# The first chunk's slots in another order: mixer norm and transposes ahead of the MLP, int4 unpacking on VectorE

## The diff under test

On TensorE, in slots 1 to 9, the transposes of the mixer's normalised tokens to features stand ahead of the MLP's first matmuls instead of between them. On ScalarE the mixer's normalisation follows straight after the MLP's, and `mixer_input` (the SiLU that gives `y`) comes ahead of `win_out`. The dequantisation of the weight tile (int to float, scale and offset) leaves ScalarE for VectorE, where it stands with the unpacking of the nibbles early in the slot; so does `weight_lo`. GpSimd adds the sparse correction right behind the mixer's root, and in all slots the root for the next MLP comes before `carry`. The amount of work is the same.

```diff
--- before.py
+++ after.py
@@ -458,6 +458,12 @@
                 nc.gpsimd.tensor_tensor(state[:, l, st, 1:2], turned[:, 0, 1:2], turned[:, 1, 0:1],
                                         ALU.subtract).then_inc(state_ready, 1)
 
+            def add_ortho(w):
+
+                pool.wait_ge(deq_ready, w + 1)
+                pool.wait_ge(w_loaded[w % 2], 32 * (w // 2 + 1))
+                nc.gpsimd.tensor_tensor(w_nat[w % 2], w_deq, w_nat[w % 2], ALU.add).then_inc(w_ready, 1)
+
             power_steps = [0]
 
             def square(lev):
@@ -527,6 +533,8 @@
                     square(lev)
                 if m is not None:
                     root(0, m)
+                if w is not None and w > 0:
+                    add_ortho(w)
                 if n >= 0:
                     for f in fr[2:] if n == 0 else fr[:1]:
                         for q in after(f):
@@ -542,14 +550,12 @@
                         double_table(lev, l)
                 if mid is not None:
                     root_w(1, mid)
-                if w is not None:
-                    pool.wait_ge(deq_ready, w + 1)
-                    pool.wait_ge(w_loaded[w % 2], 32 * (w // 2 + 1))
-                    nc.gpsimd.tensor_tensor(w_nat[w % 2], w_deq, w_nat[w % 2], ALU.add).then_inc(w_ready, 1)
+                if w == 0:
+                    add_ortho(w)
+                if mlp_of(n + 1) is not None:
+                    root(1, mlp_of(n + 1))
                 if m is not None and m + STAGES_PER_CHUNK < STAGES:
                     carry(m)
-                if mlp_of(n + 1) is not None:
-                    root(1, mlp_of(n + 1))
                 if n > 0:
                     for f in fr[1:]:
                         for q in after(f):
@@ -658,6 +664,8 @@
                     nc.scalar.activation(decay[:, :], small[:, 2, :], ACT.Tanh).then_inc(decay_ready, 1)
                 if c is not None:
                     normalise(1, c, n)
+                    if filling(n) and m is not None:
+                        normalise(0, m, n)
                     b, k = TURN["mlp features", c]
                     act.wait_ge(filled[b], k + 1)
                     if c > 0:
@@ -671,11 +679,12 @@
                             act.wait_ge(fin_lo_ready, final_of(n - 1) + 1)
                     nc.scalar.activation(yn[:, :], bank[b][:, :], ACT.Identity, bias=col("ln2_b", layer(c)),
                                          scale=col("ln2_w", layer(c))).then_inc(drained[b], 1)
+                if m is not None:
+                    if c is None or not filling(n):
+                        normalise(0, m, n)
+                    mixer_input(m)
                 if filling(n) and win_of(n) is not None:
                     win_out(win_of(n))
-                if m is not None:
-                    normalise(0, m, n)
-                    mixer_input(m)
                 if g is not None and not filling(n):
                     normalise(2, g, n)
                 if n <= 0:
@@ -696,12 +705,6 @@
                                              bias=col("b1", layer(c) * FT + j)).then_inc(drained[b], 1)
                         if j in (1, 2) and fr:
                             front_out(fr[0], j - 1)
-                        if j == 1 and w is not None:
-
-                            act.wait_ge(offsets_ready, w + 1)
-                            nc.scalar.activation(w_deq, offsets.rearrange("p i two -> p (i two)"), ACT.Identity,
-                                                 bias=minus_8_scales[:, w:w + 1],
-                                                 scale=col("scales", w)).then_inc(deq_ready, 1)
                 if g is not None and filling(n):
                     normalise(2, g, n)
                 if mid is not None:
@@ -909,6 +912,21 @@
                     vv.tensor_tensor(w_lo[:, at, cols], bank[b][:, :].rearrange("p (k o) -> p k o", k=KH),
                                      w_hi[:, at, cols].bitcast(fp32), ALU.subtract).then_inc(drained[b], 1)
 
+            def unpack(w):
+
+                dve.wait_ge(w_loaded[w % 2], 32 * (w // 2 + 1))
+                nib = nibbles_in[w % 2]
+                if w > 0:
+                    dve.wait_ge(w_ready, w)
+                vv.tensor_scalar(offsets[:, :, 0], nib, 15, None, ALU.bitwise_and).then_inc(offsets_ready, 1)
+                vv.tensor_scalar(offsets[:, :, 1], nib, 4, 15, ALU.logical_shift_right,
+                                 ALU.bitwise_and).then_inc(offsets_ready, 1)
+                if w == 0:
+                    dve.wait_ge(tables_shared, 1)
+                dve.wait_ge(offsets_ready, 2 * (w + 1))
+                vv.tensor_scalar(w_deq, offsets.rearrange("p i two -> p (i two)"), col("scales", w),
+                                 minus_8_scales[:, w:w + 1], ALU.mult, ALU.add).then_inc(deq_ready, 1)
+
             for n in SLOTS:
                 m, c, g, fr = mixer_of(n), mlp_of(n), final_of(n), fronts_of(n)
                 mid, bk, w = middle_of(n), back_of(n), weight_of(n)
@@ -930,6 +948,11 @@
                 if before is not None:
                     residual("back", 1, before)
                 if filling(n):
+                    if w is not None and w > 0:
+                        unpack(w)
+                    before = weight_of(n - 1)
+                    if before is not None and mid is None and n > 1:
+                        weight_lo(before)
                     for f in fr[:1]:
                         front_stats(f)
                 before = final_of(n - 1)
@@ -960,9 +983,6 @@
                                      ALU.subtract).then_inc(yn_lo_ready, 1)
                 if n == 1:
                     prep_lo(0)
-                before = weight_of(n - 1)
-                if before is not None and mid is None:
-                    weight_lo(before)
                 if mid is not None:
                     dve.wait_ge(xr_biased, mid + 1)
                     residual("Wout", 0, mid)
@@ -984,15 +1004,8 @@
                     dve.wait_ge(drained[b], k + 1)
                     vv.tensor_scalar(minus_8_scales[:, :], par[:, PAR["scales"]:PAR["scales"] + OT], -8.0, None,
                                      ALU.mult).then_inc(tables_shared, 1)
-                if w is not None:
-                    dve.wait_ge(w_loaded[w % 2], 32 * (w // 2 + 1))
-                    nib = nibbles_in[w % 2]
-                    if w > 0:
-                        dve.wait_ge(w_ready, w)
-                    vv.tensor_scalar(offsets[:, :, 0], nib, 15, None, ALU.bitwise_and)
-                    vv.tensor_scalar(offsets[:, :, 1], nib, 4, 15, ALU.logical_shift_right,
-                                     ALU.bitwise_and).then_inc(offsets_ready, 1)
-
+                if w == 0:
+                    unpack(w)
 
                 if m is not None:
                     l, st = layer(m), stream(m)
@@ -1190,6 +1203,8 @@
                     to_tokens(("final tokens", g), h[:, g % BATCH, :])
                 if filling(n) and win_of(n) is not None:
                     win(win_of(n), KH, K)
+                if m is not None and filling(n):
+                    to_features(("mixer features", m), 0, ("mixer tokens", m))
                 if bk is not None and bk > 0:
                     big(bk, 0, 0, KH)
                 if mid is not None:
@@ -1217,8 +1232,6 @@
                             mm(ps[:, :], W1_hi[:, layer(c), at], yn_hi[:, :], start=True, stop=False)
                             mm(ps[:, :], W1_lo[:, layer(c), at], yn_hi[:, :], start=False, stop=False)
                         if 0 in pieces:
-                            if m is not None and filling(n):
-                                to_features(("mixer features", m), 0, ("mixer tokens", m))
                             pe.wait_ge(yn_lo_ready, c + 1)
                         for j in pieces:
                             b, k = TURN["W1", c, j]
```

## The computation

```python
def body(h, p):                                   # four layers
    y = silu(layernorm(h, l1w, l1b))
    y = sconv(y, pr + 1j * pi, lr + 1j * li)      # linear recurrence along the sequence
    h = h + y * scl
    y = layernorm(h, l2w, l2b)
    y = silu(einsum('bld,fd->blf', y, w1) + b1_)  # MLP
    return h + einsum('blf,df->bld', y, w2) + b2_
...
h = layernorm(h, lnl_w, lnl_b);  x = x + einsum('bld,vd->blv', h, Wout) + bout
...
offs = stack([packed & 15, packed >> 4 & 15], axis=-1).reshape(OUT, IN)
w = (offs - 8.0) * scales + w_ortho
x = x + einsum('bsi,oi->bso', layernorm(x), w)
```

## Where the time went without the edit

| | us |
|---|---|
| median of 3 runs | 920.68 (920.31 to 921.03) |
| the profiled execution's own time | 924.39 |
| its span in the trace | 922.6 |

### One profiled run, no edit

One profiled execution on the slowest core, in us unless ns is written; L12 is line 12 of the kernel. 1 busy time (PEld: TensorE's weight loads), 2 busy tenths in 40 slices (PEclk: granted clock), 3 DMA queues, 4 the chain that ended last, 5 costly groups with the idle time before them and its releaser, 6 DMA issues.

```text
span 922.6 us, 11595 instructions
## 1 busy us (share of the span) xinstructions
PE 842.0 (91%) x3826; PEld 637.8 (69%) x3826; DVE 605.2 (66%) x1257; ACT 439.3 (48%) x777; POOL 359.9 (39%) x534
## 2 busy tenths in 40 slices
PE   4777777777899999999999999999999999999998
PEld 4565454555577777787777777777777777788886
DVE  6757788777867676778767675756666666334442
ACT  4655665566745454546455555545444443322111
POOL 4546667655534343434434343422222222222210
PEclk9779797888999999999999999999999999999999
DMA  7222121121102111112112111111111111121211
GB/s 275 92 69 80 57 81 58 57 90 60 45 23 73 66 69 69 68 69 70 46 69 70 69 69 46 47 46 39 50 50 47 46 46 46 47 77 61 92 69 46
DMA packets 18705, 61.07 MB, mean 66 GB/s; under 512 B 1939, under 2 KB 3030, under 8 KB 18646
## 3 DMA queue, kind: packets, MB, share of 16 engines
q1 hardware_dynamic: 18596, 60.32, 18.7%
q10 hardware_dynamic: 50, 0.01, 0.0%
HBM read 43.55 MB, written 16.78 MB: 65 GB/s over the span
## 4 chain that ended last, share of the span: by engine, by line
PE 79%; DVE 8%; ACT 8%; issue 4%; POOL 0%; DMA 0%; ACTq 0%; POOLq 0%
PE bank L1097 14%; PE bank L1099 14%; PE bank L1098 14%; PE bank L1235 9%; PE bank L1144 7%; PE bank L1091 5%; PE bank L1084 4%; PE bank L1077 4%; PE bank L1217 3%; ACT normed L577 3%; PE bank L1218 3%; PE bank L1225 2%; DVE z_last L1027 2%; DVE z L1018 1%; DVE z L1011 1%
## 5 line engine op out<-in xcount | busy, mean ns | idle before, releaser
L1097 PE MATMUL bank<-w_hi,x_hi 128*128 128x512 f32 x512 | 210.5, 411 | 1.0 <-DVE x_lo L924 1.0
L1098 PE MATMUL bank<-w_lo,x_hi 128*128 128x512 f32 x512 | 202.2, 395 | 0.0
L1099 PE MATMUL bank<-w_hi,x_lo 128*128 128x512 f32 x512 | 202.2, 395 | 0.0
L695 ACT ACTIVATE ff<-bank,par 128x512 f32<-128x512 f32 x128 | 84.4, 686 | 158.3 <-PE bank L1225 158.3
L443 POOL TENSOR_TENSOR rstd<-var,minus_half 128x4 f32<-128x4 f32 x72 | 76.9, 1068 | 204.6 <-DVE var L867 204.5
L874 DVE TENSOR_TENSOR xr<-bank,xr 128x512 f32<-128x512 f32 x128 | 86.4, 689 | 92.8 <-PE bank L1099 92.8
L426 POOL TENSOR_TENSOR rstd_w<-var_w,minus_half 128x1 f32<-128x1 f32 x64 | 48.5, 758 | 239.7 <-DVE var_w L854 238.2
L1235 PE MATMUL bank<-ff,W2T 128*128 128x512 f32 x256 | 128.8, 602 | 5.9 <-ACT ff L695 5.8
L862 DVE BATCH_NORM_STATS2 bn<-bank 128x6 f32<-128x256 f32 x144 | 54.6, 420 | 92.0 <-PE bank L1077 91.5
L1099 PEld LDWEIGHTS bank<-w_hi,x_lo 128*128 128x128 f32 x512 | 96.1, 188 | 23.7
L577 ACT ACTIVATE normed<-bank,shift,rstd 128x128 f32<-128x128 f32 x288 | 108.2, 466 | 7.1 <-POOL shift L445 7.1
(11 more groups left out here) (134 smaller groups left out, 1355.0 us busy)
## 6 DMA issues: line engine op xcount, KB each, us to landing
xr<-in_L_attn_x_dram SPq DMA_DIRECT2D x36, 512.0 KB, 4.1
out_dram<-xr SPq DMA_DIRECT2D x32, 512.0 KB, 2.9
xin<-in_L_attn_x_dram SPq DMA_DIRECT2D x26, 512.0 KB, 3.3
xr<-in_L_ffn_w_ortho_dram SPq DMA_DIRECT2D x8, 512.0 KB, 3.3
xr<-n_L_ffn_base_packed_dram SPq DMA_DIRECT2D x8, 256.0 KB, 3.6
xr<-in_L_attn_W_dram SPq DMA_DIRECT2D x1, 1024.0 KB, 5.1
z<-in_L_attn_Win_dram SPq DMA_DIRECT2D x1, 512.0 KB, 8.2
normed<-in_L_attn_Wout_dram SPq DMA_DIRECT2D x1, 512.0 KB, 6.4
```

The lines of the kernel that those rows point to most:

```text
L695: nc.scalar.activation(ff[:, j % 2, :], bank[b][:, :], ACT.Silu, bias=col("b1", layer(c) * FT + j)).then_inc(drained[b], 1)
L1097: mm(ps, hi, w_h, start=first, stop=False)
L1098: mm(ps, hi, w_l, start=False, stop=False)
L1099: return mm(ps, lo, w_h, start=False, stop=last)
```

## Expected

In slots 1 to 9 a loop through four engines sets the pace, with TensorE full behind them. Four to five slots each at +0.4 and +0.15 us add 2.5 us, giving 923.0 us, range 915.5 to 927.5.

## Timing with the edit

The kernel needs nearly the same time, 0.29% less.

| | us |
|---|---|
| before, median of 6 runs | 920.26 (919.50 to 921.03) |
| after, median of 6 runs | 917.43 (916.73 to 918.62) |
| ratio | 0.9971, 95% interval 0.9958 to 0.9984 |
| after, the profiled execution's own time and its span | 917.11 and 915.3 |

The change makes the kernel faster by 0.29%, 2.7 us.

What follows compares the result with a forecast made beforehand.

Steps and rivals of the forecast that it cites:

- nearly all of the gain is gone: Mixer's root in slots 1 to 9: starts near 129.3 instead of 126.39, so the four normalisations end at 132.1 instead of 132.4.
- The carry: On GpSimd, 2.9 us hidden ahead of the MLP's root before, now on the loop between that root and the mixer's root.
- 0.4 of loss: In a slot with a projection, y ends at 134.4 against 133.97 before; about +0.15 us in the other slots.
- Nothing changes behind the first chunk: Behind slots 1 to 9 TensorE is full, and no effect is expected there.
- The dequantisation: Was beside the loop on ScalarE; costs VectorE about 1.2 us, mostly in a gap.
- The way named for the other side: Loop hides slots held by ScalarE: eight slots at 19.8 instead of 20.2 us give 917.5 us; faster had 0.32.
- 2.5 us on top of 920.68: Four to five slots each of +0.4 and about +0.15 us give +2.5 us, for a forecast of 923.0 us.

## Afterwards

### Why the prediction was wrong

The forecast was 923.0 us and a slower kernel; measured were 917.43 us and a kernel faster by 0.29%. The range, 915.5 to 927.5 us, held the time, and the direction was wrong.

**The main cause of the outcome.** Before the change GpSimd's 1024-wide add, which puts the weight's dequantised and sparse parts together, ran in each of 8 slots while VectorE was ending its recurrence. VectorE's copy of two numbers, which stands in the loop between the scan and `h`, lasted 2.15 us instead of 0.17 until the add was done. With the add cut to 8 columns and nothing reordered, the kernel before took 900.98 us instead of 919.88 (ratio 0.9792). Eight copies account for 16 of these 19 us. The change moves the add to the start of the slot, where it overlaps VectorE's statistics and the split that reads PSUM, and there no long stall shows but in the first of the eight; the copy takes 0.17 us in all slots. Only the unpacking, dequantisation and split early on VectorE with the add early on GpSimd, without the other moves, took 911.46 us against 919.88. Only the mixer's norm and transposes and the MLP's root moved ahead, with the add left late, took 926.29 us. What the add's move brought was then mostly lost again, as follows.

**The step that failed: what moves between `h` and `y` is all that changes, and there "nearly all of the gain is gone".** The forecast added up the root, the normalisations and `y`, and so put a change of the time from the rotation to the next `h`, 8.6 us, at nothing. In these 8.6 us stood the copy of 2 elements at 2.15 us. It has the largest share of any line, 15.5%, in the chain of waits from 118 to 146 us, and I read it as the copy's own time. A copy of 2 elements that takes three times as long as a product of 512 (0.68 us) is being held; its end, 120.48, together with the add's, 120.46, tells by whom. So a gain of 8 times 2 us was missing from the sum.

**The carry: right sign, wrong size per slot.** The forecast put the carry on the loop with 2.9 us, as measured before. Behind the root it took 1.4 us (122.25 to 123.66): its two multiplications took 2.05 us together before, beside VectorE's rotations, and 0.98 in the new place. From `h` to the end of `y` the loop took 10.72 us before (123.25 to 133.97) and 9.76 after (118.71 to 128.47) in the slot compared: a gain of 1.0 us where 0.4 of loss was forecast. That the carry does cost was right: with it put back ahead of the root the changed kernel took 909.73 us instead of 917.43 (ratios to before 0.9881 and 0.9971).

**The turn table: missed.** The forecast held that only the order on ScalarE and the carry set the loop. VectorE's rotation, the product of `y` with the turn table ahead of the scan, needs in slots 2, 4 and 6 the last doubling of that table on GpSimd, and the doubling now stands behind the add and behind the carry and the mixer's root. Before, it ended in time (133.4, with `y` at 133.97); after, the rotations waited 12.4 us in three slots. This is why slots of 16.5 us alternate with slots of 21.8. With that doubling moved one slot ahead, the wait was gone and the time fell by 0.5%. Some of the rest came back as a root that started 2.5 us late, and, in the first of the eight slots, as a copy that was held for 2.12 us again.

**What was right, and what was luck.** Nothing changes behind the first chunk: the traces are 7.32 us apart at the eleventh copy (286.32 and 279.00 us) and 7.3 at the end of the spans. The dequantisation takes 0.81 us on VectorE (about 1.2 forecast). The way named for the other side gave 917.5 us, next to what was measured, but by another mechanism, so this is luck: it had all slots at 19.8 us, and not one of the six between 98.60 and 210.01 us has that length. They are 16.5 to 18.0 or near 21.7. A small slip has no weight: 2.5 us on top of 920.68 are 923.2, not 923.0.

**The sum as the runs give it.** With the unpacking, dequantisation, split and add moved, 8.4 us are gained (0.9909). With the mixer's norm and transposes moved as well it is 10.9 us (0.9881); the two intervals overlap a little, so a gain of the norm and transposes is not shown. With the root for the MLP ahead of the carry, which completes the change, 8 us are lost again, and 2.7 remain (0.9971). The first 8.4 can be taken apart only roughly. The add in its old place was worth 19 us. In the whole changed kernel the same cut of the add was worth 8 us (0.9886 against 0.9971), by its own length ahead of the table's doubling and by a stall of two rotations in the first of the eight slots. That leaves 11 us for the add's move, 3 more than the 8.4. How much of these 3 is the work that VectorE took over, how much the overlap of these costs, and how much TensorE's granted clock, which was higher with the add cut in the old place (0.975 to 0.982 against 0.965 to 0.970), stays open.

### What to carry to other kernels

Read the duration of each instruction on the path against its size and against its other executions: a minimum of 168 ns beside a maximum of 2155 is a stall inside the instruction, and here the profile listed no wait for it. Then look for the other engine's instruction that ends at the same moment. Where VectorE carries the loop, put long GpSimd instructions beside VectorE work that the trace shows at its usual length under them (here the statistics, and the split that reads PSUM and one tile in SBUF), and count what stands behind them on GpSimd: here the reorder took away a stall of 2 us in each of 8 slots and lost most of that at two other spots, and the parts measured one by one (911.46 us for the weight's work and the add alone, 909.73 us for these with the mixer's norm and transposes) beat the whole (917.43 us).

### What the runs showed of the hardware

- The hold is not only on the copy. A scan was held by GpSimd's add (with only the norm, the transposes and the root moved, two scans took 4.51 us instead of 2.45, and 20 scans 12 us more), and so was a product of two SBUF tensors (two of them 3.47 us instead of 1.29).
- The hold was as long for the small instruction as for the large: the copy of 2 elements lost 2.0 us and the scan of 512 lost 2.1 (4.51 against 2.45), nearly the add's own 2.35 us.
- Not every VectorE instruction was held. Under the add in its new place the statistics of a tile in SBUF took 0.67 to 0.68 us for 512 elements, and the split, which reads PSUM and one tile in SBUF, 0.68 to 0.69 us, both as elsewhere.
- It works both ways. The same 1024-wide add on GpSimd took 2.35 us beside those statistics and 2.96 us when it began during a scan; two of GpSimd's 2-element products took 0.57 us together with no rotation beside them and 2.05 us beside VectorE's rotations.
